# An attention-and-FFN sandwich on eight cores: a wider last column block, another order of ropes and front projections, and another path for the residual

### What is the reference?

```python
# x: (2, 4096, 4096) f32; H = 32 heads of DH = 128, one shared K and V head
def attn(x):
    Q = (x @ Wq.T).reshape(B, S, H, DH).transpose(0, 2, 1, 3)
    K = x @ Wk.T;  V = x @ Wv.T
    Qr = Q * cos + _rotate_half(Q) * sin
    Kr = K * cos + _rotate_half(K) * sin
    # windows of 512 at a stride of 256, sigmoid weights over their sum, overlaps blended
    out = _sliding_window_attn(Qr, Kr, V, SCALE, 512)
    return out.transpose(0, 2, 1, 3).reshape(B, S, HD) @ Wo.T
def ffn(x):
    base = x @ base_W.T
    probs = softmax(x @ router_W.T);  top 2 of 8 experts, weights rw
    mid = einsum('bsd,edr->bser', x, lora_A) * w_dense
    return base + einsum('bser,erd->bsd', mid, lora_B) * 2
x = x + layernorm(attn(layernorm(x)))
x = x + layernorm(ffn(layernorm(x)))
```

### What does the change do?

Four things are changed. The last column block of the second product is 768 wide per tile (512 in one bank and 256 in another), ahead of it come six full slabs and one of 256 columns; the last 768 columns are read from PSUM by the statistics and the normalization without being copied to SBUF, the others go to a new buffer `zt`, and the output buffers are five instead of six. Ropes stand between the two blends of a step, with other gaps and another order of the units. The residual x is loaded in f32 in two halves of 2048 columns through SyncE's queue instead of as bf16 through GpSimd's. In the front, the loads of the first four heads' weights wait for nothing but the loads of K's and V's weights ahead of them in the queue; three tiles of head 0 are projected after the fourth transposed tile, heads 4 and 5 of the list of units (rows 512 and on of heads 0 and 1) go tile by tile, and K and V are one after the other in one bank.

```diff
 UNITS = ([(h, 0) for h in range(NQF)] + [(h, 1) for h in range(NQF)]
-         + [(h, f) for h in range(NQF, H) for f in range(2)])
+         + [(h + e, f) for h in range(NQF, H, 2) for f in range(2) for e in range(2)])
+FRONT = {3: [(0, (0, 1, 2))], 4: [(0, (3,)), (1, None)],
+         5: [(4, (0,)), (5, (0,)), (2, None)], 6: [(4, (1,)), (5, (1,)), (3, None)],
+         7: [(4, (2,)), (5, (2,))], 8: [(4, (3,)), (5, (3,))], 9: [(6, None)], 10: [(7, None)]}
+FRONT_ROPE = {5: (0, 1), 6: (2,), 7: (3,), 9: (4, 5), 10: (6,), 11: (7,)}
-GAPS = [5, 5, 3, 5, 4, 2, 4, 3]
+GAPS = [5, 5, 3, 5, 4, 2, 3, 3]
-GAPS_END = [2, 2, 1, 1, 1, 1, 1, 1]
+GAPS_END = [3, 3, 2, 2, 1, 1, 2, 1]
+NFULL = 6
+ZC = 3328
...
-                out[i][0 if k < 2 else 1 if k < 7 else 2].append(u)
+                out[i if k < 5 else i + 1].append(u)
...
 # sync_body
+        def residual(t, h):
+            e.dma_start(out=xre[h][:, :], in_=x_ext[(t + 2) * 128:(t + 3) * 128, 2048 * h:2048 * (h + 1)]
+                        ).then_inc(s_xre[h], 16)
+        e.wait_ge(s_at, NSTEP)
+        residual(0, 0)
+        residual(0, 1)
         for t in range(NT):
-            e.wait_ge(s_add, t + 1)
+            e.wait_ge(s_add, 2 * t + 1)
+            if t + 1 < NT:
+                residual(t + 1, 0)
+            e.wait_ge(s_add, 2 * t + 2)
+            if t + 1 < NT:
+                residual(t + 1, 1)
             e.dma_start(out=x1_dram[t * 128:(t + 1) * 128, :], in_=y[:, t, :]).then_inc(s_x1w[t & 1], 16)
...
 # gpsimd_body
         for h in range(NQF):
-            e.wait_ge(s_x[h & 1][1], x_at(h + 2))
             head(h)
...
-        residual(0)
-        residual(1)
-        for p in range(6, 34):
-            piece(p)
-        for t in range(2, NT):
-            residual(t)
-        for p in range(34, 38):
+        for p in range(6, 38):
             piece(p)
...
 # tensor_body, front
-            fill(g, 33)
-            if k >= 4:
-                fill(front, 32)
-        fill(front, 32 * len(UNITS))
+            fill(g, 65)
+            for u, tiles in FRONT.get(k, ()):
+                if tiles is None:
+                    fill(q_units(UNITS[u:u + 1]), 33)
+                else:
+                    q_tiles(u, tiles)
...
+        def q_tiles(u, tiles):
...
+            for t in tiles:
+                k = 4 * f + t
+                for d in range(32):
+                    m = e.matmul(q_bank(u)[:, 128 * t:128 * t + 128], wq_s[h % 4][:, d, :], ln_of(d, k),
+                                 start=(d == 0), stop=(d == 31))
...
 # tensor_body, end (two pieces of 16 x 256 for columns 3072 to 3328 go before it, 8 tiles each)
         for t in range(NT):
+            ba, bb = ps[BK[2 * (t % 4)]], ps[BK[2 * (t % 4) + 1]]
+            e.wait_ge(s_yev, 8 * NFULL + 2 * t + 2) if t < 4 else e.wait_ge(s_tfree, t - 3)
             for d in range(32):
-                b_mm(NSLAB - 1, t, d)
-            b_rider(NSLAB - 1, t)
...
+                e.matmul(ba[:, :], ln2T[:, d, t * 128:(t + 1) * 128], wp_s[p % 6][:, d % 8, :],
+                         start=(d == 0), stop=False)
...
+            for d in range(32):
...
+                e.matmul(bb[:, 0:256], ln2T[:, d, t * 128:(t + 1) * 128], wh_s[p % 6][:, d % 16, :],
+                         start=(d == 0), stop=False)
...
 # vector_body
         for i in range(NSTEP):
-            for u in places[i][0]:
-                q_rope(u)
             blend(i, 0)
-            for u in places[i][1]:
+            for u in places[i]:
                 q_rope(u)
             blend(i, 1)
-            for u in places[i][2]:
-                q_rope(u)
...
-            e.scalar_tensor_tensor(y[:, t, :], y[:, t, :], rstd[t & 1][:, :], xre[t & 1][:, :],
-                                   ALU.mult, ALU.add, accum_out=sum2[t & 1][:, :]).then_inc(s_add)
+            for h in range(2):
+                c = slice(2048 * h, 2048 * (h + 1))
+                e.wait_ge(s_xre[h], 16 * (t + 1))
+                e.scalar_tensor_tensor(y[:, t, c], y[:, t, c], rstd[t & 1][:, :], xre[h][:, :],
+                                       ALU.mult, ALU.add, accum_out=sum2[t & 1][h][:, :]).then_inc(s_add)
...
 # scalar_body, end
             for q in range(4):
...
+                if q < 3:
+                    e.activation(out=o[:, :], in_=zt[:, t, 1024 * q:1024 * (q + 1)], func=AF.Identity,
+                                 scale=rstd[p][:, :], bias=nmr[p][:, :]).then_inc(s_apf)
+                else:
+                    e.activation(out=o[:, 0:256], in_=zt[:, t, 3072:ZC], func=AF.Identity,
+                                 scale=rstd[p][:, :], bias=nmr[p][:, :])
+                    e.activation(out=o[:, 256:768], in_=ps[BK[2 * (t % 4)]], func=AF.Identity,
+                                 scale=rstd[p][:, :], bias=nmr[p][:, :]).then_inc(s_apf)
+                    e.activation(out=o[:, 768:1024], in_=ps[BK[2 * (t % 4) + 1]][:, 0:256], func=AF.Identity,
+                                 scale=rstd[p][:, :], bias=nmr[p][:, :]).then_inc(s_tfree)
```

More of the change, by code:

```diff
@@ L59, in _rope_places @@
 def _rope_places():
-    out = [([], [], []) for _ in range(NSTEP)]
+    out = [[] for _ in range(NSTEP)]
     done, u = 0, 2 * NQF
@@ L117, in build_program @@
     wp_s = [sb(f"wp{i}", (128, 8, OC), BF16, woff[i]) for i in range(6)]
+    wh_s = [w.rearrange("p a b -> p (a b)").rearrange("p (a b) -> p a b", a=16) for w in wp_s]
     wk_s = sb("wk_s", (128, 32, 128), BF16, X0)
@@ L135, in build_program @@
     ra_s = sb("ra_s", (128, 32, 136), BF16, X0 + 16384)
-    xre = [sb(f"xre{i}", (128, D), BF16, X0 + 25088 + 8192 * i) for i in range(2)]
+    xre = [sb(f"xre{i}", (128, D // 2), F32, X0 + 25088 + 8192 * i) for i in range(2)]
+    x1r = [sb(f"x1r{i}", (128, D), BF16, X0 + 25088 + 8192 * i) for i in range(2)]
     brd = [sb(f"brd{i}", (128, OC), BF16, X0 + 41472 + 1024 * i) for i in range(2)]
@@ L140, in build_program @@
     bny_a = sb("bny_a", (128, 4, 8, 6), F32, X0 + 46080)
-    OST = [X0 + 4096 * i for i in range(4)] + [X0 + 16384, X0 + 20480]
-    ost = [sb(f"ost{i}", (128, 1024), F32, OST[i]) for i in range(6)]
+    OST = [R1 + 53248 + 4096 * i for i in range(3)] + [X0 + 16384, X0 + 20480]
+    ost = [sb(f"ost{i}", (128, 1024), F32, OST[i]) for i in range(5)]
+    BNZ = [X0 + 46080 + 256 * i for i in range(4)] + [CONST + 832 + 256 * i for i in range(3)] + [X0 + 24576]
+    bnz = [sb(f"bnz{i}", (128, 9, 6), F32, BNZ[i]) for i in range(8)]
     identB = sb("identB", (128, 128), BF16, CONST)
@@ L149, in build_program @@
     bny_b = sb("bny_b", (128, 4, 8, 6), F32, CONST + 832)
-    late = sb("late", (128, 14), F32, CONST + 448)
+    late = sb("late", (128, 16), F32, CONST + 448)
     nmr1 = [late[:, i:i + 1] for i in range(8)]
-    sum2 = [late[:, 8 + i:9 + i] for i in range(2)]
-    nm2 = [late[:, 10 + i:11 + i] for i in range(2)]
-    ss2 = [late[:, 12 + i:13 + i] for i in range(2)]
+    sum2 = [[late[:, 8 + 2 * i + h:9 + 2 * i + h] for h in range(2)] for i in range(2)]
+    nm2 = [late[:, 12 + i:13 + i] for i in range(2)]
+    ss2 = [late[:, 14 + i:15 + i] for i in range(2)]
     small = sb("small", (128, 78), F32, CONST + 1600)
@@ L193, in build_program @@
     s_x1r = [sem("s_x1r0"), sem("s_x1r1")]
-    s_out = [sem(f"s_out{i}") for i in range(6)]
+    s_out = [sem(f"s_out{i}") for i in range(5)]
     s_ch = sem("s_ch")
@@ L240, in build_program @@
     s_yev = sem("s_yev")
+    s_ta = sem("s_ta")
+    s_tb = sem("s_tb")
+    s_tfree = sem("s_tfree")
     s_vf = sem("s_vf")
@@ L256, in w_piece, with q_bank @@
         return 16 * ((8 if p % 6 < 4 else 0) + p // 6 + 1)
+    def q_bank(u):
+        return ps[(6, 7, 4, 5)[u % 4]] if u < 2 * NQF else ps[6 + (u & 1)]
     def last_unit(h):
@@ L302, in sync_body @@
                 e.dma_start(out=out_hbm[t * 128:(t + 1) * 128, 1024 * p:1024 * (p + 1)],
-                            in_=ost[n % 6][:, :]).then_inc(s_out[n % 6], 16)
+                            in_=ost[n % 5][:, :]).then_inc(s_out[n % 5], 16)
             if t + 2 < NT:
-                e.dma_start(out=xre[t & 1][:, :], in_=x1_dram[(t + 2) * 128:(t + 3) * 128, :]
+                e.dma_start(out=x1r[t & 1][:, :], in_=x1_dram[(t + 2) * 128:(t + 3) * 128, :]
                             ).then_inc(s_x1r[t & 1], 16)
-        for i in range(6):
-            e.wait_ge(s_out[i], 16 * ((32 - i + 5) // 6))
+        for i in range(5):
+            e.wait_ge(s_out[i], 16 * ((32 - i + 4) // 5))
         e.nop()
@@ L321, in piece @@
                 s, k = (p - 6) // 4, (p - 6) % 4
-                if k < 3:
+                if p == 63:
+                    e.wait_ge(s_ymm, 8 * (NFULL + 1))
+                elif k < 3:
                     e.wait_ge(s_wf, 3 * s + k + 1)
@@ L415, in kv @@
         def kv(k):
-            kb, vb = ps[2 + (k & 1)], ps[4 + (k & 1)]
+            bank = ps[2 + (k & 1)]
             e.wait_ge(s_t1e, 4 * (k + 1))
@@ L420, in kv @@
             if k >= 2:
-                e.wait_ge(s_kfree, k - 1)
                 e.wait_ge(s_ve, k - 1)
```

(127 more changed lines are left out.)

36 lines of the change are left out of this document (14 added, 22 removed).

### What did one profiled run look like?

The page is one execution under the profiler, slowest core; times in us unless marked ns, Lnnn a source line. Parts: engine busy times, 40 slices in busy tenths (PEclk is TensorE's granted clock), DMA queues, the critical chain, the costliest instruction groups (busy, mean ns, idle before and its releaser), DMA issues.

```text
span 1773.6 us, 26903 instructions; the slowest of 8 cores (1765.9 to 1773.6 us)
## 1 busy us (share of the span) xinstructions
PE 1649.0 (93%) x10056; PEld 854.1 (48%) x10056; DVE 733.5 (41%) x1871; ACT 566.1 (32%) x819; POOL 62.3 (4%) x120
## 2 busy tenths in 40 slices
PE   2799999999999999979999999998899999999991
PEld 2666455555455555444444444444454444444440
DVE  4686577776677677651001110046420110011145
ACT  3554444444444444441001110036620110011155
POOL 0000000000000000001000000000000000000000
PEclk8899999999999999999999999998899999999996
DMA  9956133222233222308844444459909444444269
GB/s 262 247 193 137 31 57 63 50 49 48 48 54 67 49 49 48 60 14 138 149 77 72 71 80 84 74 95 216 200 14 144 77 75 72 74 76 78 43 197 324
DMA packets 28062, 175.38 MB, mean 99 GB/s; under 512 B 3488, under 2 KB 4512, under 8 KB 9120
## 3 DMA queue, kind: packets, MB, share of 16 engines
q0 software_dynamic: 16704, 113.35, 38.5%
q1 hardware_dynamic: 11232, 60.32, 10.2%
HBM read 261.84 MB, written 25.17 MB: 162 GB/s over the span
## 4 chain that ended last, share of the span: by engine, by line
PE 82%; DVE 7%; DMA 7%; issue 3%; ACT 2%; DVEq 0%; SPq 0%; ACTq 0%; POOLq 0%
PE ps_all L492 23%; PE ps_all L390 23%; PE ps_all L610 22%; PE ps_all L470 5%; PE ps_all L454 4%; DMA xst<-x_ext 3%; DMA out<-ost 1%; DMA wp<-base_p 1%; PE ps_all L425 1%; PE ps_all L424 1%; PE ps_all L411 1%; DVE ost L843 1%; DMA x_scratch<-y 1%; PE ps_all L586 1%; PE ps_all L620 1%
## 5 line engine op out<-in xcount | busy, mean ns | idle before, releaser
L390 PE MATMUL ps_all<-ln1T,wq 128*128 128x512 bf16 x2048 | 520.0, 380 | 0.0
L610 PE MATMUL ps_all<-wp,ln2T 128*128 128x512 bf16 x2048 | 457.4, 381 | 9.6 <-DMA wp<-base_p 8.7
L492 PE MATMUL ps_all<-wp,attn_T 128*128 128x512 bf16 x2048 | 455.5, 381 | 2.1 <-DVE rt L686 1.4
L905 ACT ACTIVATE sig<-ps_all,kbias_s 128x512 bf16<-128x512 f32 x384 | 255.7, 686 | 296.7 <-PE ps_all L454 293.8
L610 PEld LDWEIGHTS ps_all<-wp,ln2T 128*128 128x128 bf16 x2048 | 200.1, 98 | 249.4 <-issue 13.2
L492 PEld LDWEIGHTS ps_all<-wp,attn_T 128*128 128x128 bf16 x2048 | 200.5, 98 | 240.3 <-issue 6.9
L390 PEld LDWEIGHTS ps_all<-ln1T,wq 128*128 128x128 bf16 x2048 | 193.2, 98 | 200.4 <-issue 2.0
L971 ACT ACTIVATE y<-ps_all 128x512 bf16<-128x512 f32 x64 | 38.1, 595 | 347.5 <-PE ps_all L620 347.5
L932 ACT ACTIVATE y<-ps_all 128x512 bf16<-128x512 f32 x64 | 37.9, 597 | 343.6 <-PE ps_all L492 343.6
L831 DVE BATCH_NORM_STATS2 bny_a<-y 128x6 f32<-128x512 bf16 x32 | 21.9, 692 | 302.2 <-ACT y L971 302.2
L764 DVE BATCH_NORM_STATS2 bny_a<-y 128x6 f32<-128x512 bf16 x32 | 21.9, 692 | 291.7 <-ACT y L932 291.7
(11 more groups left out here) (87 smaller groups left out, 1024.3 us busy)
## 6 DMA issues: line engine op xcount, KB each, us to landing
wq<-wq_p POOLq DMA_DIRECT2D x32, 1024.0 KB, 8.8
wp<-wo_p POOLq DMA_DIRECT2D x32, 1024.0 KB, 9.0
wp<-base_p POOLq DMA_DIRECT2D x32, 1024.0 KB, 10.1
xst<-x_ext SPq DMA_DIRECT2D x24, 1024.0 KB, 10.9
out<-ost SPq DMA_DIRECT2D x32, 512.0 KB, 4.6
xre<-x_ext POOLq DMA_DIRECT2D x8, 1024.0 KB, 14.5
x_scratch<-y SPq DMA_DIRECT2D x8, 1024.0 KB, 11.4
xre<-x_scratch SPq DMA_DIRECT2D x8, 1024.0 KB, 8.7
```

The source lines that it names most:

```text
L390: m = e.matmul(bank[:, :], wq_s[h % 4][:, d, :], ln1T[:, d, 512 * f:512 * (f + 1)], start=(d == 0), stop=(d == 31))
L492: m = e.matmul(ps[BK[t]][:, :], attn_T[:, d, t * 128:(t + 1) * 128], wp_s[p % 6][:, d % 8, :], start=(d == 0), stop=(d == 31))
L610: m = e.matmul(b_bank(s, t)[:, :], ln2T[:, d, t * 128:(t + 1) * 128], wp_s[p % 6][:, d % 8, :], start=(d == 0), stop=False)
L905: e.activation(out=sig[i & 1][:, j, :], in_=ps[n % 3], func=AF.Sigmoid, scale=SCALE, bias=kbias_s[:, c * 6 + j:c * 6 + j + 1]).then_inc(s_sig)
```

### How fast was the old version?

| what | value |
|---|---|
| time, 3 runs | 1808.23 us median, 1778.16 to 2070.13 |
| the profiled execution: its own time | 1775.27 us |
| its span, slowest core | 1773.6 us (the eight cores 1765.9 to 1773.6) |
| mean granted TensorE clock of the cores | 0.974 to 0.981 |
| PE busy | 1649.0 us, 93% |
| DVE busy | 733.5 us, 41% |
| ACT busy | 566.1 us, 32% |
| share of the chain that ended last | PE 82%, DVE 7%, DMA 7%, issue 3%, ACT 2% |
| longest stretches of the chain without PE | 20.30 and 18.13 us on loads of x near 19 and 47 us; 13.55 us on a write of x1 at 1193 us; 22.82 us on a weight piece at 1246 us; all of it behind 1737 us |

### Faster or slower?

About level: a run takes 0.29% more time than it did.

The changed kernel takes 1782.7 us (median of 16 runs) against 1777.4 us for the kernel before (16 runs): a ratio of 1.0029, 95% interval 1.0021 to 1.0038, so 0.3% slower. Some executions of either kernel run longer, with a lower granted clock on one die or both; the two medians include them, the ratios and all times of the experiments leave them out. The profiled execution spans 1780.4 us on its slowest core.

A forecast was written before the change was run, and what follows sets the result against it. The prediction took TensorE as the bound nearly everywhere, with gains only from its idle stretches and what follows its last matmul. It summed 1775 - 20 - 14 - 3 = 1738 us, said 1740, range 1720 to 1775 us.

The forecast's parts named there:

- The front: Transposes waiting 38.2 us for normalized tiles: three tiles of a head (about 5 us) fill a part; 3 us counted saved.
- The tile-by-tile stage: The middle's 16 us of waits for a weight piece and transposes come from crowded transfers; the f32 residual counted 0.
- The attention: TensorE waits 20.2 us for blends held up by a rope; ropes moved between the blends save 14 us.
- The end: After the last matmul: the wider tile opens the tail some 29 us earlier; 21 us saved, less 1 us for rider matmuls.
- The slower ending: Ungated weights delay early x tiles and residual reads delay x1 writes, starving TensorE twice: about 1815 us, chance 0.06.

### Why was the prediction wrong?

The forecast was 1740 us, from 1720 to 1775; the measured time is 1782.7 us, 0.3% slower than before. **The main cause is that the front's weight loads no longer wait for tiles of x (their gates are gone), with the residual's new path second.** With only the gates put back the kernel took 1760.1 us, with only the residual's loads put back 1767.8 us, with both 1747.1 us against 1775.5 us for the kernel before beside it. What the rest of the change brings is thus 28 us, and the two parts take it back and 5 us more. The stages below are those of the table of five, as medians over the cores.

- **The front, forecast 3 us faster, measured 28.8 us slower.** The step that failed is "The weights now compete with x for a saturated queue, so I count 3 us". The competition was seen but priced at next to nothing, as if work that has to be moved anyway could be moved early for free. But TensorE was waiting for tile 2 of x, and not for head 0. With four heads' weights asked for at 13 us, GpSimd's queue took 70.6% of the transfer engines from 12 to 60 us (41.3% before) and left x 31.2% instead of 58.9%, so tile 2 was normalized 25.2 us late. Taking the gates out of the kernel before, and changing nothing else, made it slower by 1.0% (1794.1 us), with the first score 19.1 us later; putting them back into the changed kernel brought 21.7 us of the 28.8. About 7 us stay with the front's new order; that two heads' weights, now asked for at the same moment, meet the last tile of x is the likely reason and was not isolated. The three tiles of head 0 that TensorE now projects early (5.4 us) came after its wait of 30.1 us for tile 2, and so could not shorten it.
- **The tile-by-tile stage (last slab of the first product, residual, start of the second layer), forecast unchanged, measured 10.1 us slower.** The step that failed is "The f32 residual moves as much from DRAM, and its reads now stand ahead of the writes of x1; I count 0". The bytes from DRAM were counted, but not the waits that the new path makes. Two whole tiles were loaded ahead before; now it is one tile in two halves, a load of 8 to 9 us and its add of 2.4 us take turns, 11.2 us a tile against 10.6 us of TensorE's work, and the last load, among four weight pieces that no longer stand behind it, takes 22.8 us. With the residual put back as before the stage was back at 569.3 us (570.6 before, 580.7 after). By TensorE's waits on the slowest cores, some 6.5 us go with the turns and 5 us with the last load; no run separates them, nor format and queue from the look-ahead. That a short look-ahead costs is shown in another form: with bf16, the old queue and one tile ahead instead of two the stage took 606.4 us, but there the waiting loads also held back four weight pieces by up to 39 us.
- **The attention, forecast 14 us faster, measured 17.2 us.** The size is right, the mechanism mostly not. The forecast put the 20.2 us of waits for blends down to ropes in their way. But only 8.0 us of them lay before 740 us, where the ropes are (they fell to 0.6 us); 12.2 us lay behind it, 11.6 of them after the last rope of a unit, where steps have few matmuls to fill their gaps (they fell to 4.7 us). So at most about 8 us can come from the ropes' new place, and that the 14 us came out is luck: the part behind 740 us fits the new gaps (15 matmuls where there were 10 in each of the last steps, and four such steps instead of six), which the forecast did not name. No run separates the two edits.
- **The end, forecast 21 us less 1 us, measured 18.4 us less 1.3 us.** The mechanism is as forecast: a wider last block opens the tail earlier, and 15.3 us instead of 33.7 us stand behind the last matmul.
- **The slower ending.** The forecast named this pair, ungated weights and residual reads that stand in the way, as its rival, at about 1815 us, and gave slower 6%. One half was right: the weights hold up an early tile of x. The other half had the wrong mechanism, since it is the residual loads themselves, and not the writes of x1, that the chain runs through.

With gates and residual put back the kernel took 1747.1 us, 7 us above the forecast. Its front was still 6.9 us slower than the kernel before's where 3 us faster was forecast; attention and the tile-by-tile stage (17.8 and 4.9 us faster) made up for a part of that.

### What carries over to other kernels?

Where the transfer engines are full, a gate on a load that is not needed yet is a priority and not an idle wait: before one is taken away, ask which load on the critical path shares the engines with it, and price the delay by shares. Equal bytes are not equal cost: when a buffer's format changes, count the tiles in flight, add up the turn of load and use, and compare it with the time that the consumer's step takes. Look at what stands behind a load in its engine's program as well: a load that waits holds back all of it. And a sum of several changes that moves the time by 0.3% can hide 35 us of gain and 40 us of loss; compare stage by stage.

### What did the hardware show that was not expected?

The two queues did not share the saturated engines evenly. From 12 to 60 us in the changed kernel, with both holding work for most of the stretch, GpSimd's queue of weight loads took 70.6% of the engines' time and moved 5.60 MB, while SyncE's took 31.2% and moved 4.84 MB. The megabytes are those written. A weight load reads f32 and writes bf16, so it reads twice as many: 11.2 MB. Per megabyte read the two queues are alike, 6.3% and 6.4% of the engines' time in this stretch. In this kernel a load that converts f32 to bf16 is thus priced by what it reads.

The Trainium skill, "DMA: Bandwidth & Descriptors", section "Queues, rings and completion order", says that each DMA engine takes turns between the queues that hold work, a packet at a time. The profile's counts (763 and 974 packets) are near enough for such turns, if these are the page's packets, with packets of the weight queue that take longer: 70.6% over 763 against 31.2% over 974 is nearly three times the engine time for each. No run here shows the order of the turns themselves.

A small load ahead in the same queue cost more than its size: with the two rope tables of the halo, 512 KB together, asked for ahead of x tile 2 in the changed kernel, the tile's second half was there 12.3 us later (68.2 against 55.9 us, each on its run's slowest core), and the time stayed the same (1782.9 us). At the 4.84 MB that this queue moved in 48 us, 512 KB are an estimated 5 us.
